# Tile loops of a mixture-of-experts stage, written out instead of looped

## The edit

The Fori loops of the expert stage on TensorE, VectorE, SyncE and (batches 0 to 2) ScalarE become Python loops, so each round stands in the code with a constant index. Waits, addresses in DRAM and row indices that came from the loop counter are constants. The expert numbers are still loaded into registers at the same places, and each engine does the same tiles in the same order.

```diff
 def staged(eng, rounds, body):
-    body(0)
-    body(1)
-    with eng.Fori(2, rounds - 1) as i:
+    for i in range(rounds):
         body(i)
-    body(rounds - 1)
...
                     dve.wait_ge(picked_done[0], 16 * TOP * SIZES[0])
-                    with dve.Fori(2, 2 + SIZES[0]) as i:
+                    for i in range(2, 2 + SIZES[0]):
                         step(i)
                         mix(0, i - 2, 1)
...
-                    with dve.Fori(start, ROUNDS[n] - 1) as i:
+                    for i in range(start, ROUNDS[n] - 1):
                         step(i, lambda u: mix(1, U * i + (u - U * start), 1))
...
                 step(0)
                 step(1)
-                with pe.Fori(0, (ROUNDS[n] - 3) // PER_LOAD) as i:
+                for i in range((ROUNDS[n] - 3) // PER_LOAD):
                     es = load_experts(pe, e_regs, n, PER_LOAD * i + 2)
                     for k in range(PER_LOAD):
                         step(PER_LOAD * i + (2 + k), es[U * k:U * k + 2 * U - 1])
```

## The program it belongs to

```python
gate_logits = xf @ Wg + bg
top_w, top_i = jax.lax.top_k(gate_logits, 2)
top_w = jax.nn.softmax(top_w, axis=-1)
w_dense = jnp.sum(jax.nn.one_hot(top_i, E) * top_w[..., None], axis=1)
for e in range(E):                       # E = 8, D = 128, H = 512
    h = jax.nn.gelu(xf @ W1[e] + b1[e], approximate=False)
    out = out + w_dense[:, e:e + 1] * (h @ W2[e] + b2[e])
x = x + out
```

## The kernel as it stood

| what | value |
|---|---|
| measured time, median of 3 | 1322.03 us (1321.51 to 1322.21) |
| span of the profiled execution | 1320.4 us |
| instructions | 26586 |
| TensorE busy over the span | 976.5 us (74%) |
| VectorE busy | 752.3 us (57%) |
| GpSimd busy | 298.3 us (23%) |
| bias after up (L1167), VectorE | 156 of 692 ns |
| up (L1540), TensorE | 312 of 630 ns |
| down (L1557), TensorE | 1248 of 277 ns |
| scatters (L436), GpSimd | 128 of 969 ns |
| first gathers (L448), GpSimd | 64 of 991 ns |
| "issue" pauses of TensorE in batch 2, start | 1071.30, 1107.17, 1139.80, 1174.70 us |
| their lengths | 3.30, 2.96, 3.47, 3.39 us |

### One profiled run, no edit

How to read it: one execution, slowest core, us unless ns; L and a number is a source line. 1 busy time by engine, 2 the same in 40 slices (tenths; PEclk the granted TensorE clock), 3 DMA queues, 4 the chain that set the end, 5 groups by cost and what they waited for, 6 DMA issues and landing times.

```text
span 1320.4 us, 26586 instructions
## 1 busy us (share of the span) xinstructions
PE 976.5 (74%) x8347; PEld 701.9 (53%) x8348; DVE 752.3 (57%) x2998; ACT 416.9 (32%) x1405; POOL 298.3 (23%) x292
## 2 busy tenths in 40 slices
PE   0840899987878877776488937388999988889960
PEld 0310677765655655555365334166767756666640
DVE  5889466665646756544574798733333334355325
ACT  0710322223522224422155625132333323323320
POOL 1047000000000000000000001677774067000676
PEclk9975655555555555555589868598999999989985
DMA  6000340000000000000000060133332133111443
GB/s 164 1 0 0 134 179 1 2 2 2 2 1 2 2 2 1 2 2 1 1 0 1 0 207 9 56 97 96 104 103 78 52 88 98 52 43 47 120 128 94
DMA packets 81515, 65.21 MB, mean 49 GB/s; under 512 B 12675, under 2 KB 75014, under 8 KB 80518
## 3 DMA queue, kind: packets, MB, share of 16 engines
q1 hardware_dynamic: 65440, 44.33, 10.8%
q0 software_dynamic: 8192, 16.79, 4.4%
q10 hardware_dynamic: 7782, 2.77, 0.8%
HBM read 30.82 MB, written 33.03 MB: 48 GB/s over the span
## 4 chain that ended last, share of the span: by engine, by line
PE 49%; DVE 20%; issue 9%; ACT 9%; POOL 9%; DVEq 2%; DMA 2%; SPq 1%; ACTq 0%; POOLq 0%
PE ps L1390 13%; PE ps L1557 7%; PE ps L1540 7%; PE ps L1331 4%; PE ps L1548 4%; POOL x_slots L436 4%; ACT T L564 3%; DVE ps L942 3%; DVE ig L939 3%; DVE h_hi L945 3%; ACT ps L570 3%; POOL nrm L448 2%; POOL cols L448 2%; PE ps L1461 2%; PE ps L1438 2%
## 5 line engine op out<-in xcount | busy, mean ns | idle before, releaser
L436 POOL DMA_INDIRECT x_slots<-nrm,slot x128 | 124.0, 969 | 738.3 <-DVE slot L1121 699.9
L1167 DVE TENSOR_TENSOR hid<-ps,hid 128x512 f32<-128x512 f32 x156 | 107.9, 692 | 159.3 <-PE ps L1540 104.1
L1390 PE MATMUL ps<-h_hi,Vp 128*128 128x32 f16 x2295 | 107.8, 190 | 100.7 <-DVE h_hi L945 99.5
L1540 PE MATMUL ps<-hid,x_T 128*128 x312 | 170.6, 630 | 0.1
L1557 PE MATMUL ps<-hid 128*128 x1248 | 167.2, 277 | 2.9 <-DVE y_out L1174 2.9
L1390 PEld LDWEIGHTS ps<-h_hi,Vp 128*128 128x128 bf16 x2295 | 81.2, 105 | 161.3 <-DVE h_hi L945 155.9
L1557 PEld LDWEIGHTS ps<-hid 128*128 128x128 f32 x1248 | 153.6, 194 | 3.7 <-issue 3.7
L633 ACT ACTIVATE hid<-ps 128x512 f32<-128x512 f32 x156 | 93.2, 597 | 187.7 <-PE ps L1548 186.5
L1331 PE MATMUL ps<-cols,Ux 128*128 128x128 f32 x384 | 150.8, 496 | 0.0
L564 ACT ACTIVATE T<-ps 128x64 f32<-128x64 f32 x256 | 57.3, 224 | 255.1 <-PE ps L1390 255.1
L1548 PEld LDWEIGHTS ps<-ident,hid 128*128 128x128 f32 x624 | 77.8, 144 | 99.4 <-issue 70.0
(11 more groups left out here) (212 smaller groups left out, 1453.7 us busy)
## 6 DMA issues: line engine op xcount, KB each, us to landing
x_in<-x_slots SPq DMA_DIRECT2D x156, 64.0 KB
y_slots<-y_out SPq DMA_DIRECT2D x156, 64.0 KB
x_slots<-hid SPq DMA_DIRECT2D x6, 1344.0 KB, 13.0
rows<-x SPq DMA_DIRECT2D x8, 512.0 KB, 10.5
hid<-L_ffn_W SPq DMA_DIRECT2D x16, 256.0 KB, 4.9
out<-rows SPq DMA_DIRECT2D x10, 256.0 KB
hid<-L_ffn_b SPq DMA_DIRECT2D x1, 2048.0 KB, 9.4
x_slots<-nrm,slot POOLq DMA_INDIRECT x128, 2.3
```

What stands on the lines that cost most here:

```text
L436: nc.gpsimd.indirect_dma_start(x_slots[n], bass.IndirectOffsetOnAxis(ap=slot[:, k, g:g + 1], axis=0), nrm[:, g, :], None).then_inc(scatter ...
L1167: nc.vector.tensor_tensor(h_pre[:, v, :], ps[:, v, :], b1e[:, bass.ds(e * F, F)], ALU.add).then_inc(biased, 1)
L1390: mm = nc.tensor.matmul(ps[:, bank0 + k, col:col + B], Vp[:, part, k * P:(k + 1) * P], h[:, :], start=False, stop=True, skip_group_check=True)
L1540: nc.tensor.matmul(ps[:, v, :], x_T[:, v, :], w1e[:, bass.ds(e * F, F)], start=True, stop=True).then_inc(up_done, 1)
```

## Measured

The edit saved 1.1% of the run time.

With the loops written out the kernel takes 1308.92 us (median of 4 runs, 1303.68 to 1311.43) against 1322.12 us (four runs of it by now): the ratio is 0.9893, with a 95% interval of 0.9872 to 0.9915, so 13.2 us or 1.1% are gained.

A forecast was written before the change was run, and what follows sets the result against it. The prediction took TensorE to bound the expert stage. It summed 7 us for TensorE's pauses in batch 2, 3 us for VectorE's mixing rounds and 1 us for batch 1 to 11 us: 1311 us, range 1297 to 1325 us.

The forecast's parts named there:

- TensorE bounds the stage at 2.30 us per tile: Expert stage, about 910 to 1224 us: TensorE limits it, an undisturbed tile taking 2.30 us of back-to-back matmuls.
- only batches 1 and 2 count: Expert stage: scatters on GpSimd hide batch 0's gains; the 114 tiles of batches 1 and 2 hold some 52 us of pauses.
- the gathers after batch 2 move with its end one for one: After batch 2's last rows are stored, a chain of GpSimd gathers runs to the end and shifts equally with it.
- VectorE is the limit in the mixing rounds of batch 2: Batch 2 mixing rounds: VectorE limits them, a round taking 7.2 to 8.2 us against 6.9; its 1.25 us load stays.
- The step that failed: TensorE's pauses in batch 2, 3.30 us: the extra 2.0 us was put down to loop code arriving late, not the load.
- the load explains no more than a pause of 1.3 us: TensorE ahead of its four-round body: loading 14 registers explains batch 1's 1.28 us pause by itself, not batch 2's extra 2.0.
- the pause of 1.3 us in batch 1 stays: TensorE in batch 1: the 1.28 us pause ahead of the four-round body is the register load and remains after the change.
- TensorE's four long pauses and the slow clock behind them: Batch 2: 2.0 us of pause and about 1.5 us of slower clock at each; up to 14 us, half counted, 7 us.
- For VectorE I counted 3 us: Batch 2 mixing rounds: branch and wait arithmetic of 0.2 to 0.4 us in some ten rounds give 3 us.
- For batch 1 I counted 1 us: Batch 1 of the expert stage: removing the loops gives 1 us.
- The rival: Straight code fetched for every tile: ten 2 us TensorE stalls, each with slower clock, end at 1335 us; chance of slower 0.16.

## Looking back

### Why the prediction was right in its total and wrong in its parts

**The main cause.** The kernel went from 1322.12 to 1308.92 us because VectorE's sequencer no longer has to run the loop's counter, its branch and the arithmetic of wait values in the rounds in which VectorE also mixes rows and TensorE waits for it. With VectorE alone written out the kernel took 1313.24 us against 1321.94, 8.7 us of the 13.2; with VectorE alone put back in loops it took 1315.0 us, 6.1 us worse than the written-out kernel. In the trace one such round needs 2.92 us from the down bias to the next up bias before and 2.20 us after. In batch 2 the tiles behind seven such rounds each save 0.77 to 0.81 us, and the twelve tiles behind any round of VectorE, away from TensorE's long pauses, save 6.6 us together.

The cost does not hang on the branch standing between the mixing and the register load: with the branch moved ahead of the mixing, and the order of the other work kept, the stretch took 2.95 us and the kernel 1321.28 us against 1321.31. A branch outside this stretch wasn't tried, and how the cost divides between branch, counter and wait values is known from the trace alone: the second of two mixing operations starts 0.38 us after the first where it was 0.52 us, and the load of expert numbers into registers, which stood 0.41 us behind that operation's start, starts with it. The smaller part of the gain is TensorE's: its eight pauses for the loads of 14 expert numbers in batches 1 and 2 are 3.7 us shorter together, and with TensorE alone back in loops the kernel took 2.4 us longer, though with overlapping intervals.

The Trainium skill ("Advanced Engine Details and Errata", Control Flow Timing) gives a compare-and-branch about 108 ns. In this trace the branch's own record is 0.06 us on VectorE, with the next record 0.20 us after its start, and 0.21 us on TensorE where its loop goes round again, with the next 0.27 us after its start; the measurement decides.

**What was right.** I said that TensorE bounds the stage at 2.30 us per tile, that only batches 1 and 2 count, and that the gathers after batch 2 move with its end one for one. All three hold: after the change nearly every tile away from the pauses takes 2.30 us, and the stretch from the first gelu of batch 3 to the end is 93.8 us in both kernels. That VectorE is the limit in the mixing rounds of batch 2 holds too. The forecast of 1311 us lies 2.1 us above the measured time. Its parts do not fit as well, so the total is right by luck as much as by the mechanism.

**The step that failed.** I put 2.0 us of each of TensorE's four long pauses in batch 2 down to the loop's code arriving late. Straight code has the pauses too: 2.79 to 2.90 us, against 2.96 to 3.47 in the loop. The pause is the load of 14 expert numbers. Its record is 3.35 to 3.51 us long in batch 2 in the loop and 3.42 to 3.47 us in straight code, against 1.3 to 1.7 us in batch 1. I took it from batch 1 that the load explains no more than a pause of 1.3 us, which is true only there, as the loads of batch 2 start elsewhere in the table. I also said that the pause of 1.3 us in batch 1 stays; it fell to 0.84 to 1.04 us. With the table padded so that each of TensorE's 14-register loads starts at a multiple of 16 bytes of it, the loads of batch 2 took 1.5 us, the pauses 0.8 to 0.9 us, and the kernel 1297.0 us against the 1308.9 of the written-out one. The Trainium skill ("Runtime: NRT & Kernel Launch", Instruction fetch mechanics) gives a register load about 200 ns per register, by which 14 would take 2.8 us, an estimate; here it was 1.5 us from one kind of start and 3.4 us from the other, so the measurement decides.

**Terms that were mis-sized.** For TensorE's four long pauses and the slow clock behind them I counted 7 us. These pauses shrank by 1.8 us together, because the load starts 1.2 us before TensorE runs out of matmuls where it started 0.6 to 1.0 us before; with TensorE alone back in loops the kernel took 1311.28 us against the 1308.92 of the written-out one. In the profiled execution another 4.6 us were gained in the tiles around the pauses, which I put down to the clock (over 1060 to 1210 us its mean was 0.95 of 2.4 GHz before, which is 15 us at 1.2 GHz, and 0.99 after, which is 3 us). This execution is the fastest of four, so the typical share of the clock may well be smaller. What makes the clock fall behind one pause and not behind another isn't shown. For VectorE I counted 3 us, 0.2 to 0.4 us a round, where up to 0.8 us a round and 6.6 us in all were measured in the trace. The round has a computed value behind the wait of each operation and the counter beside it, one behind another, and this sum was larger than I allowed. For batch 1 I counted 1 us, and it gave 3.7 us: 1.9 in TensorE's four pauses and 1.7 in the tiles behind VectorE's rounds. The low terms and the high one made up for each other.

**The rival.** Fetching the code was to stall TensorE ten times, for 2 us each, in straight code. The instruction queues moved 120 packets instead of 101, and nearly all plain tiles of batches 1 and 2 stay at 2.30 us. One trace of the fetching may be there. From 1105 us to the end of batch 2 the queue q8 moved nothing in the kernel before, and six packets of 16 KB in the kernel after. In batch 2, one tile of the kernel after took 2.79 us, and the chain of waits there runs over a load of x_in, the rows that a tile works on:

```profile
1174.84 3.41 DMA x_in<-x_slots
```

One packet of code was moved during this load. The same tile took 3.07 to 3.29 us in the three other kernels with TensorE written out, and 2.30 to 2.38 us in the four with TensorE in loops. So straight code on TensorE cost 0.4 to 1.0 us there; that it did so by its fetching isn't shown. The Trainium skill ("Runtime: NRT & Kernel Launch", Instruction fetch mechanics) says that straight code is streamed in, and that a taken branch breaks the fetching ahead where its target isn't in the pages held; the first half agrees with the plain tiles. Of the second half no run here shows a case: with TensorE in its loops the long pause at the first entry, where no jump back has been taken, is 3.30 us, and those after a jump are 2.96 to 3.47 us.

**What stays open.** The written-out kernel's times spread over 7.8 us (1303.68 to 1311.43), those of the kernel before over 2.3. The granted clock over the whole run goes from 0.739 in the fastest to 0.732 in the slowest, but only the fastest has a trace, so where the others lose time isn't shown. The gains of single engines needn't add up either (8.7 us for VectorE alone, 2.4 for TensorE behind it, none for SyncE and ScalarE), as one engine's wait hides another's.

### What to carry to other kernels

Where two engines hand tiles back and forth, price a loop by the sequencer's records between one operation and the next on the engine that the other waits for, not by its branch alone: here it was 0.7 us a round on VectorE, and with SyncE and ScalarE alone back in loops the kernel took 1308.3 us, no more than with all of them written out. When the profile calls a pause "issue", look for register loads in the sequencer's own records before blaming the code. Then look at where a load starts: padding the table brought 11.9 us on top of the written-out loops, nearly as much as these (13.2 us). The padding wasn't tried with the loops kept.

### What the runs showed of the hardware

The time of a register load depended on its start in the table. Row n begins 248n bytes into it, and each expert number has 4 bytes. TensorE's 14-register loads start 8 bytes past a multiple of 16 in batches 0 and 2 (3.35 to 3.9 us) and at a multiple of 16 in batch 1 (1.3 to 1.7 us). VectorE's 5-register loads advance by 12 bytes a round, and in batches 1 and 2 every fourth, the one at a multiple of 16, took 0.6 to 0.7 us, the others 1.2 to 1.5 us. After padding, the batch 0 load of TensorE fell from 3.9 to 1.5 us too, and in batch 2 VectorE's short loads came two rounds later, where the multiples of 16 then were. The offsets count from the start of the table; where the table itself lies, and so what the exact rule is, wasn't tried.

In the second of two dependent mixing operations the wait on a constant was folded into the operation itself, while the wait on a register's value had a sequencer record of its own: the operation started 0.38 us after the first with the one and 0.52 us with the other. Other waits on constants kept a record of their own (0.02 us on VectorE, 0.05 on TensorE).
